# A parallel-in-time recurrence: chunks of 4 in two chains of 128 columns, inputs laid into PSUM by VectorE, output in four parts

### What does this kernel compute?

```python
x = x + conv_ref(_gn(x), conv_W, conv_b)          # deformable sampling: offsets by a 3x3 convolution
t = tokens(x)                                     # (16, 256, 32)
t = t + attn_ref(_ln_t(t))                        # softmax(q q^T / sqrt(32)) q
t = t + ffn_ref(_ln_t(t), W, V, gamma, beta)

def ffn_ref(x, W, V, gamma, beta):
    Wx = einsum('bti,hi->bth', x, W)
    Wx = (Wx - mean) * rsqrt(var + 1e-5) * gamma + beta     # mean, var over all tokens
    def step(yt, wx_t):
        yt = sigmoid(wx_t + yt @ V.T)
        return (yt, yt)
    _, ys = scan(step, zeros((16, 32)), swapaxes(Wx, 0, 1)) # 256 steps in time
    return swapaxes(ys, 0, 1)
```

### What does the change do?

- CHUNK 8 becomes 4, PASSES 3 becomes 4, SKIP 5 becomes 2: 2 + 4 + 4 + 4 = 14 steps of 256 columns. Each step is split into two chains of 128 columns with semaphores of their own.
- A step's inputs are written into PSUM by VectorE (scaled straight from the projection), and the V matmul accumulates on them. The identity matmuls of the inputs and the normalised copy in SBUF are gone, the latter except in the repeat loop.
- The tokens are turned into PSUM, kept in SBUF by VectorE, and added to the turned states when the result is written.
- The output goes out in four parts: three issued by SyncE, one by ScalarE.
- The projection's four parts lie side by side in two banks, and its statistics are taken in two instructions of 512 columns.
- The lists of calls on TensorE, VectorE and ScalarE are put in another order in many places.

```diff
-CHUNK = 8
-PASSES = 3
-SKIP = 5
+CHUNK = 4
+PASSES = 4
+SKIP = 2
+CHAINS = 2
...
+            sp.wait_ge(result_done, OUT_HALF)
+            for g in range(CHAINS):
+                store_part(sp, 0, g)
+            sp.wait_ge(result_done, CHUNK)
+            store_part(sp, 1, 0)
...
+            def sigmoid_pass(n, first, k, turn=True):
                 for s in range(first, CHUNK):
+                    for c in range(CHAINS):
+                        i = n + s - first
+                        act.wait_ge(pre_ready[c], i)
+                        act.activation(states(k, s)[:, chain(c), :], pre(i if turn else 1, c).rearrange("p (q c) -> p q c", c=NCH),
+                                       ACT.Sigmoid, bias=gb[:, 1:2]).then_inc(state_done[c], 1)
...
+            act.wait_ge(result_done, CHUNK)
+            store_part(act, 1, 1)
...
# TensorE
             for i, (k, s) in enumerate(steps[1:], 1):
-                pe.wait_ge(state_done, i)
-                recurrent(k, s).then_inc(pre_ready, 1)
...
-                if i + 1 < STEPS:
-                    inputs(steps[i + 1][1], True, False)
+                pe.wait_ge(inputs_laid, i)
+                for c in range(CHAINS):
+                    pe.wait_ge(state_done[c], i)
+                    recurrent(i, k, s, c).then_inc(pre_ready[c], 1)
                 if k == PASSES - 1 and s >= 1:
                     out_states(k, s - 1, i, s - 1)
...
# VectorE: order of the calls, two of the places
             double_spread()
             group_sums(0)
             group_centre(0)
             group_sums(1)
             group_square_sums(0)
+            group_centre(1)
             grid_points()
-            turn_sums()
-            group_centre(1)
+            group_square_sums(1)
             group_root(0)
...
             add_residual(2)
-            normalise(1, 0, n2s[:, :, 0, :])
             reciprocals(3)
             scale_attention(3)
             add_residual(3)
+            normalise(1, 0, n2s[:, :, 0, :])
             normalise(1, 1, n2s[:, :, 1, :])
             normalise(1, 2, n2s[:, :, 2, :])
+            normalise(1, 3, n2s[:, :, 3, :])
             statistics(0)
-            normalise(1, 3, n2s[:, :, 3, :])
             statistics(1)
-            statistics(2)
-            statistics(3)
...
+            def lay_inputs(i, s):
+                dve.wait_ge(primed, (i + 1) % 2 + 1)
+                if i >= 3:
+                    for c in range(CHAINS):
+                        dve.wait_ge(state_done[c], i - 1)
+                dst = pair[(i + 1) % 2][:, :].rearrange("p (g x) -> p g x", g=CHAINS)[:, :, 0:P]
+                dve.tensor_scalar(dst.rearrange("p g (q c) -> p g q c", c=NCH), step_inputs(s).rearrange("p (g q) c -> p g q c", g=CHAINS),
+                                  gmv[:, 0:1], bscale[:, 0:1], ALU.subtract, ALU.mult).then_inc(inputs_laid, 1)
...
+            for i, (k, s) in enumerate(steps):
+                if i >= 1:
+                    lay_inputs(i, s)
+                if 2 <= i < 2 + CHUNK:
+                    keep_tokens(i - 2)
+                if k == PASSES - 1 and s >= 2:
+                    keep_result(s - 2, s - 2)
...
+            keep_result(CHUNK - 2, CHUNK - 2)
```

More of the change, by code:

```diff
@@ L272, in conv_attn_rnn_kernel @@
         wx_normed = sem("wx_normed")
-        pre_ready = sem("pre_ready")
-        state_done = sem("state_done")
+        primed = sem("primed")
+        inputs_laid = sem("inputs_laid")
+        pre_ready = [sem(f"pre_ready{c}") for c in range(CHAINS)]
+        state_done = [sem(f"state_done{c}") for c in range(CHAINS)]
+        tokens_out = sem("tokens_out")
+        tokens_kept = sem("tokens_kept")
         out_ready = sem("out_ready")
@@ L303, in conv_attn_rnn_kernel, with projected, chain, pre @@
         OUT_HALF = CHUNK // 2
-        BEFORE_BN = 2
+        def projected(q):
+            return S[:, q * T:(q + 1) * T]
+        def chain(c):
+            return slice(c * QUADS // CHAINS, (c + 1) * QUADS // CHAINS)
+        def pre(i, c):
+            return pair[(i + 1) % 2][:, c * 512:c * 512 + P]
+        def token_block(s):
+            return G[s // 2][:, (s % 2) * T:(s % 2 + 1) * T]
         def out_block(s):
-            return G[s % 2][:, (s // 2) * P:(s // 2 + 1) * P]
-        def store_half(sp, half):
+            return G[s % 2][:, 0:T]
+        def store_part(eng, half, g):
             lo, hi = half * OUT_HALF * C, (half + 1) * OUT_HALF * C
[L311 to L315, removed]
+            dst = out_tok.rearrange("(b g q) (c s) h -> g (q c) b (s h)", g=CHAINS, q=QUADS // CHAINS, s=CHUNK)[g]
+            src = result[:, g].rearrange("p b s h -> p b (s h)")
+            eng.dma_start(dst[:, :, lo:hi], src[:, :, lo:hi]).then_inc(out_stored, 16)
+        STORES = 2 * CHAINS * 16
         @block.sync
@@ L351, in _ @@
                 sp.wait_ge(result_done, 2 * CHUNK)
-                store_half(sp, 0)
-                store_half(sp, 1)
+                for half in range(2):
+                    for g in range(CHAINS):
+                        store_part(sp, half, g)
                 sp.wait_ge(out_stored, 2 * STORES)
@@ L824, in out_tokens @@
                 pe.wait_ge(t_done[1], QUADS)
-                pe.matmul(out_block(s), t2[:, s, :, :].rearrange("p q c -> p (q c)"), ident[:, :],
-                          start=(s < 2), stop=False, skip_group_check=True)
+                if s == 0:
+                    pe.wait_ge(attn_scaled, QUADS)
+                for c in range(CHAINS):
+                    ins = pe.matmul(token_block(s)[:, c * P:(c + 1) * P],
+                                    t2[:, s, chain(c), :].rearrange("p q c -> p (q c)"), ident[:, :], start=True, stop=True)
+                if s % 2 == 1:
+                    ins.then_inc(tokens_out, 1)
             def project(q):
                 pe.wait_ge(ln_done[1], q + 1)
-                pe.matmul(norm_bank(1, q)[:, 0:T].rearrange("p (s c) -> p s c", s=CHUNK), wv_t[:, 0, :], n2s[:, :, q, :],
+                pe.matmul(projected(q).rearrange("p (s c) -> p s c", s=CHUNK), wv_t[:, 0, :], n2s[:, :, q, :],
                           start=True, stop=True).then_inc(wx_ready, 1)
@@ L841, in _ @@
             variances(0)
+            columns(1)
+            variances(1)
             token_columns(0)
             token_columns(1)
-            columns(1)
             convolve(0, 0)
-            variances(1)
+            images(0)
             convolve(0, 1)
-            images(0)
+            turn_weights()
             convolve(0, 2)
             convolve(1, 0)
-            turn_weights()
             convolve(1, 1)
@@ L897, in _ @@
+            spread_coords(11, 1)
+            tokens(0)
             spread_coords(9, 0)
-            inner_sums(8)
-            spread_coords(10, 1)
-            tokens(0)
             outer_sums(7)
+            inner_sums(9)
+            centre(0, 1)
+            spread_coords(12, 1)
             spread_coords(10, 0)
-            inner_sums(9)
             outer_sums(8)
-            spread_coords(11, 1)
-            centre(0, 1)
+            inner_sums(10)
+            spread_coords(13, 1)
+            outer_sums(9)
@@ L942, in _ @@
             scores(2, 0)
+            scores(2, 1)
             row_sums(1)
-            scores(2, 1)
             attend(1)
@@ L964, in _, with prime @@
             project(3)
+            def prime(parity):
+                for c in range(CHAINS):
+                    ins = pe.matmul(pre(parity, c), ident[:, :], ident[:, :], start=True, stop=True)
+                ins.then_inc(primed, 1)
             pe.wait_ge(guess_set, 1)
-            pe.matmul(pair[0][:, 0:1], wv_t[:, 1, :], guess[:, :], start=True, stop=True).then_inc(guess_ready, 1)
-            for s in range(BEFORE_BN):
-                out_tokens(s)
+            pe.matmul(pair[1][:, 8:9], wv_t[:, 1, :], guess[:, :], start=True, stop=True).then_inc(guess_ready, 1)
@@ L971, in _ @@
+            prime(1)
+            out_tokens(0)
             avg = same_h[:, :, :].rearrange("p a b -> p (a b)")
             pe.wait_ge(bn_aggr, 1)
-            pe.matmul(RB[:, T + 4:T + 5], avg, bmv[:, 1:2], start=True, stop=True)
+            pe.matmul(pair[1][:, 4:5], avg, bmv[:, 1:2], start=True, stop=True)
             pe.wait_ge(bn_own, 1)
-            pe.matmul(RB[:, T:T + 4], avg, own_mean[:, :], start=True, stop=True).then_inc(bn_groups, 1)
-            for s in range(BEFORE_BN, CHUNK):
+            pe.matmul(pair[1][:, 0:4], avg, own_mean[:, :], start=True, stop=True).then_inc(bn_groups, 1)
@@ L977, in _ @@
+            for s in range(1, CHUNK):
                 out_tokens(s)
[L979 to L987, removed]
+            pe.wait_ge(first_bias_made, 1)
@@ L988, in recurrent @@
+            pe.wait_ge(bn_eps, 1)
+            prime(0)
+            def recurrent(at, k, s, c):
+                dst = pre(at, c).rearrange("p (q c) -> p q c", c=NCH)
                 if s > 0:
-                    src = states(k, s - 1)
```

(55 more changed lines are left out.)

206 lines of the change are left out of this document (89 added, 117 removed).

### What did one profiled run look like?

One profiled execution on the slowest core, in us unless ns is written; L12 is line 12 of the kernel. 1 busy time (PEld: TensorE's weight loads), 2 busy tenths in 40 slices (PEclk: granted clock), 3 DMA queues, 4 the chain that ended last, 5 costly groups with the idle time before them and its releaser, 6 DMA issues.

```text
span 127.7 us, 3260 instructions
## 1 busy us (share of the span) xinstructions
PE 111.4 (87%) x1310; PEld 58.8 (46%) x1310; DVE 86.5 (68%) x191; ACT 73.8 (58%) x115; POOL 27.0 (21%) x53
## 2 busy tenths in 40 slices
PE   6988799999999999999998999984995599778970
PEld 2425664533333344334343645442553387556740
DVE  6259777767576977987798592799998878000251
ACT  4004624696686689878868968583646803443420
POOL 7882409474000000000000008662000010000000
PEclk9999999999999999999999999999999976999999
DMA  0447100000000000000000000000000000000023
GB/s 9 111 122 115 26 2 3 5 3 0 5 0 5 0 5 0 3 5 0 5 0 5 0 5 0 0 5 0 0 3 0 5 0 0 0 0 0 0 82 87
DMA packets 7127, 1.97 MB, mean 15 GB/s; under 512 B 5832, under 2 KB 6856, under 8 KB 7112
## 3 DMA queue, kind: packets, MB, share of 16 engines
q1 hardware_dynamic: 7112, 1.76, 6.3%
HBM read 1.23 MB, written 0.52 MB: 14 GB/s over the span
## 4 chain that ended last, share of the span: by engine, by line
PE 62%; DVE 16%; SPq 8%; ACT 6%; issue 3%; DMA 2%; DVEq 0%; ACTq 0%
PE inner_bank L726 13%; PE pair_banks L692 11%; PE norm_bank L682 7%; PE pair_banks L992 7%; PE sum_bank L744 7%; DVE rden L1192 5%; SPq L333 4%; ACT ys L588 2%; DVE t L1202 2%; PE norm_bank L765 2%; PE inner_bank L826 2%; PE pair_banks L788 2%; PE pair_banks L983 2%; DMA xt<-in_x_dram 2%; SPq L328 2%
## 5 line engine op out<-in xcount | busy, mean ns | idle before, releaser
L480 ACT ACTIVATE hats<-pair_banks,hat_mid 128x1024 f32<-128x1024 f32 x32 | 34.8, 1112 | 8.2 <-PE pair_banks L692 8.2
L1158 DVE SCALAR_TENSOR_TENSOR prod<-hats,inner_bank 128x512 f32<-128x512 f32 x32 | 20.7, 681 | 5.3 <-PE inner_bank L726 3.7
L726 PE MATMUL inner_bank<-hats,xb 32*32 32x256 f32 x512 | 17.5, 380 | 0.6 <-DVE prod L1158 0.6
L1151 DVE TENSOR_SCALAR hats<-hats 128x1024 f32<-128x1024 f32 x16 | 11.2, 702 | 5.5 <-ACT hats L480 5.3
L413 POOL TENSOR_TENSOR ex_sum<-xb 128x512 f32<-128x512 f32 x2 | 2.5, 1272 | 46.8 <-ACT xb L505 46.8
L692 PE MATMUL pair_banks<-high,spread 32*128 32x256 f16 (+1 forms) x96 | 12.2, 309 | 0.0
L726 PEld LDWEIGHTS inner_bank<-hats,xb 32*32 32x32 f32 x512 | 7.8, 104 | 9.3 <-issue 6.0
L692 PE MATMUL pair_banks<-low,spread 32*128 32x256 f16 (+1 forms) x96 | 12.0, 303 | 0.0
L1355 DVE COPY result<-inner_bank 128x128 f32<-128x128 f32 x8 | 2.3, 292 | 13.4 <-PE inner_bank L998 13.4
L588 ACT ACTIVATE ys<-pair_banks,gb 128x128 f32<-128x128 f32 x15 | 5.5, 368 | 9.2 <-PE pair_banks L992 9.2
L744 PE MATMUL sum_bank<-prod,sum 128*32 128x256 f32 x128 | 10.2, 391 | 0.0
(11 more groups left out here) (206 smaller groups left out, 184.5 us busy)
## 6 DMA issues: line engine op xcount, KB each, us to landing
xr<-in_x_dram SPq DMA_DIRECT2D x2, 256.0 KB
xt<-in_x_dram SPq DMA_DIRECT2D x8, 64.0 KB, 2.5
out_dram<-result SPq DMA_DIRECT2D x2, 256.0 KB, 2.3
wc<-in_L_conv_W_dram SPq DMA_DIRECT2D x2, 72.0 KB, 5.5
cb<-in_L_conv_b_dram SPq DMA_DIRECT2D x4, 0.1 KB, 2.4
w_nat<-in_L_ffn_W_dram SPq DMA_DIRECT2D x4, 4.0 KB, 1.7
v_nat<-in_L_ffn_V_dram SPq DMA_DIRECT2D x4, 4.0 KB, 1.6
gb<-in_L_ffn_gamma_dram SPq DMA_DIRECT2D x4, 0.1 KB, 1.7
```

The source lines that it names most:

```text
L480: act.activation(hats[:, slot % HBUF, k, :, :, :].rearrange("p h b m -> p (h b m)"), pair[1 - k][:, :], ACT.Abs, bias=hat_mid[:, 0:1]).the ...
L726: ins = pe.matmul(G[i][outs, :].rearrange("p (h b m) -> p h b m", h=2, b=2)[:, :, half, :], xb[rows, slot, j, :, :].rearrange("p c r -> p ...
L1151: dve.tensor_scalar(h, h, 1.0, 0.0, ALU.subtract, ALU.min).then_inc(hat_done, 1)
L1158: dve.scalar_tensor_tensor(out=prod[:, slot % 2, i].rearrange("p h b m -> p h (b m)"), in0=hats[:, slot % HBUF, 0, :, 2 * i:2 * i + 2, :]. ...
```

### How long did it take before?

| | us |
|---|---|
| median of three runs | 129.6 (129.48 to 134.5) |
| the profiled execution | 129.42 |
| its span in the trace | 127.7 |
| TensorE busy, whole span | 111.4 (87%) |
| VectorE busy | 86.5 (68%) |
| ScalarE busy | 73.8 (58%) |
| first sigmoid of the recurrence starts | 105.22 |
| last sigmoid ends | 123.26 |
| last copy of the result ends | 124.13 |

### Did it help?

New time over old: 0.9695, so faster.

The changed kernel takes 125.73 us (median of four, 124.99 to 126.32) against 129.73 us for the kernel before; the ratio is 0.9695 with a 95% interval of 0.9627 to 0.9762, so 4.0 us or 3% less. One of the four executions of the kernel before took 134.5 us, in a slower state of the chip, and the ratios in this document leave such executions out.

What follows compares the result with a forecast made beforehand. The prediction took latency, not engine throughput, to bound the recurrence. Its sum: 129.6 - 3.6 (recurrence) + 0.45 (last addition, stores) - 0.7 (earlier group normalisation) - 0.4 (earlier last residual) = 125.3 us, range 123.3 to 127.2.

Steps and rivals of the forecast that it cites:

- About 1.0 us a step; 3.6 us saved: Recurrence: five steps fewer save 4.7 us, 13 steps lose 0.05 each, the second chain 0.4; 3.6 us saved.
- Laying the inputs makes the step 0.05 us longer: Recurrence: VectorE lays 256 columns in some 0.5 us, only after both chains empty the buffer; about 1.0 us a step, not 0.95.
- The last addition 0.25 us longer, the stores 0.2 us: After the last sigmoid: wider result addition about 0.25 us over the 0.29 us copy; four closer, half-size stores about 0.2 more.
- The earlier group normalisation gives 0.7 us: Ahead of the recurrence: the second group normalisation comes earlier, using TensorE's idle time between 8 and 16 us; 0.7 us saved.
- Moving the normalisation behind the last residual gives 0.4 us: Ahead of the recurrence: the last residual starts earlier, but VectorE is then full anyway; 0.4 us saved.
- the forecast of 1.1 us gained ahead of the recurrence: Ahead of the recurrence: 0.7 us from the earlier second group normalisation and 0.4 us from the earlier last residual.
- Wider statistics cost nothing net: Projection's statistics ahead of the recurrence: taking them in wider instructions costs nothing net.
- The way to a slower kernel that the prediction named: Last two passes compare after 10 contraction steps, not 11; if states differ, 240 repeat steps of about 1 us, near 365 us.
- the cost behind it: After the recurrence: wider result addition about 0.25 us and four stores about 0.2 us more, 0.45 us in the sum.

### Why was the prediction right, and where its steps were not?

The measured cause, outright: the recurrence has 14 dependent steps in place of 19, and a step of twice the columns takes 1.01 us in place of 0.95, because its two chains of 128 columns run behind one another. That took the stretch from first sigmoid to last state from 18.04 to 13.97 us, 4.07 us less, and the kernel's median fell from 129.73 to 125.73 us. That the two gains are so near each other is chance: in the two profiled executions 0.87 us of the 4.07 was lost elsewhere, and the one is 3.1 us shorter than the other. The new recurrence with the old order of calls ahead of it kept 13.97 us and ran in 125.97 us; the new order with a single chain of 256 columns needed 1.32 us a step at the full clock and 1.85 us at half of it, and 133.65 us in all. The order of calls ahead adds nothing that the times show.

- "About 1.0 us a step; 3.6 us saved": right in mechanism and nearly in size. The sum was 0.47 us short, of which up to 0.1 us is rounding (its own terms, 4.75 less 0.65 and 0.4, make 3.7). The second chain cost 0.26 us at the end and not 0.4 (two sigmoids span 0.63 us, one 0.37), and the kernel before lost time that the prediction did not count: its clock was at half as the recurrence began, and its first step took 1.58 us, against 1.25 us in the changed kernel. The two matmul pairs in that step took 0.64 and 0.63 us, against 0.39 and 0.49 us later at the full clock, so by an estimate from these rows up to 0.39 us of the 4.07 is the clock's doing and not the change's.
- "Laying the inputs makes the step 0.05 us longer": this step failed, though its number came out. With one laying per chain, ended 0.26 us before it was needed, the step was still 1.01 us. What costs is that TensorE waits for two semaphores, the laying's and the state's, ahead of the first pair of a step: its weight load starts 0.11 us after the sigmoid's end and not 0.05. With the laying's wait moved to ScalarE it was 0.05 us again, and with identity matmuls in place of the laying too.
- "The last addition 0.25 us longer, the stores 0.2 us": the addition cost 0.04 us net (0.91 us from last state to last result, 0.87 before), since it takes 0.42 us against 0.29 for the copy, but starts 0.49 us after the last state and not 0.58: the first chain's states are turned while the second chain's last sigmoid still runs (turning starts at 119.66, the sigmoid ends at 119.77). The stores cost 0.25 us, so this term was right: from the last result to the end of the span it was 3.80 to 3.88 us in seven profiles with four parts, and 3.57 us before. That the size of the parts costs it was not tried alone.
- "The earlier group normalisation gives 0.7 us": right as far as the profiles show. The first coordinate matmul starts at 21.83 to 22.26 us in the six profiles with the new order, at 22.81 and 22.48 in the two with the old one; the means differ by 0.7 us, but the two old ones by 0.33 us among themselves. The runs turned back all lists at once, so the normalisation was not tried alone.
- "Moving the normalisation behind the last residual gives 0.4 us": not had in the changed kernel, and with it the forecast of 1.1 us gained ahead of the recurrence failed. In the two profiles compared the first sigmoid came 0.58 us later than before; over five profiles with the new order it started at 104.41 to 105.80 us, 105.07 on the mean, against 105.22 before and 104.92 with the old order put back. The sum had no term for the clock of TensorE. In the changed kernel TensorE had stood idle for 1.81 us from 84.6 us on, its granted clock was then at 1.2 GHz until 93 us, and VectorE waited 1.78 us for matmuls ahead of the last reciprocal; in the other four it waited 0.42 to 1.37 us. With that gap and three later ones filled with matmuls that nobody reads, the clock stayed at 2.4 GHz, the wait was gone and the first sigmoid came at 104.34 us. The stretch from the first row sums to the statistics then took 22.81 us, against 22.96 before and 23.31 with the old order and the new recurrence, both at the full clock: 0.15 or 0.50 us less for the whole new order, so 0.4 us lies within what that stretch gives while the clock holds.
- "Wider statistics cost nothing net" stood in the sum as nothing. The same layout, with the projection's parts side by side, shortened what follows them by 0.30 us (2.34 in place of 2.64 us from the aggregated statistics to the first sigmoid, 2.33 with the old order of calls). The sum had no term for it.
- The Trainium skill ("TensorE: Matmul & The Clock Gate", What's actually happening) has the array's clock either at 1.2 or at 2.4 GHz by how busy the engine has lately been, and notes that the same kernel differs from run to run in how many matmuls at its start run at the lower one. The traces agree on the two levels: the granted clock of long stretches is 0.50 or 1.00. They show such differences in the middle of a kernel too: among profiles with the same order ahead the clock was at half at somewhat different times (from 86 to 93 us in this kernel, and for parts of the time from 86 to 92 us in four variants of it).
- The way to a slower kernel that the prediction named, the loop of further passes if the last two passes did not agree, was not taken: the trace ends with one comparison, and the recurrence has its 14 steps.

So it is in part luck that the forecast of 125.3 us stood 0.4 us from the measured 125.73. The gain in the recurrence was put too low (3.6 for 4.07 us), the cost behind it too high (0.45 for 0.29 us), and both made up for part of the 1.1 us ahead of the recurrence that the lowered clock took back.

What stays open: whether the new order of calls gains anything in the median. The ratios with and without it, 0.9695 and 0.9768, have intervals that overlap. With the gaps filled the ratio is 0.9661 (0.9605 to 0.9717), which overlaps both. The store in four parts was not tried alone.

### What carries over to other kernels?

A chain of dependent matmul and activation steps is bound by latency, so fewer and wider steps pay, but only if the width is split into chains that hide behind each other: two chains of 128 columns took 1.01 us a step, one of 256 took 1.32. Before crediting a reordering, look at the granted clock in windows of the stretch behind it: a gap of TensorE that hurts nobody by itself (1.81 us here) can be followed by half the clock on work that others wait for, and one profile of it can be the worst of five. And in a tight loop of dependent instructions count the waits ahead of each instruction, not only the engines' busy time.

### What did the runs show of the hardware?

- A second semaphore wait ahead of a matmul pair delayed its start by 0.06 us even when it had been satisfied before (0.11 against 0.05 us after the sigmoid's end; the laying had ended 0.26 us before the weight load). Moved to ScalarE it cost 0.03 us there: the sigmoid started 0.56 us after the weight load in place of 0.53.
- Reading from PSUM, a sigmoid of 128 columns took 0.37 us and one of 256 columns 0.47 us: twice the columns cost 0.10 us, so by an estimate from these two some 0.27 us are fixed. A matmul pair went from 0.49 to 0.67 us with twice the columns. That is why a single wide chain is not twice as slow.
- In the recurrence the clock stayed at 1.00 with two chains, where TensorE was busy 1.35 of 2 us (old order, 106 to 114 us), and fell to half and stayed there with one chain, where it had been busy 0.86 and 1.15 of 2 us (the windows from 106 and 108 us). The single chain thus paid twice: 1.32 us a step, and then 1.85.
- Fifteen matmuls that nobody reads, put into TensorE's gaps of the attention, made the kernel no slower (124.84 us, 125.73 without them) and kept the clock: the mean over the execution was 0.993 to 1.000 in three of four, and 0.948 in one of 126.94 us, against 0.969 to 0.981 in the four without them.
